# A decoder layer on one core: reordered waits, a negated minimum for the softmax, and a bias added at the eviction

### What is the reference?

```python
x = x + attn(layernorm(x))      # A: q, k, v, scores, softmax, output: each clipped to +-8, cut to 1/4096
x = x + xattn(layernorm(x), ctx)  # B
x = x + ffn(layernorm(x))       # C

def xattn(q, kv):
    scores = einsum(q @ Wq, kv @ Wk) * 64 ** -0.5
    return (softmax(scores) @ (kv @ Wv)) @ Wo + bo

def ffn(h):                      # for the two chosen experts k
    out += top_v[k] * (relu(h @ wi.T + (h @ A[k].T) @ B[k].T) @ wo.T)
```

### Which lines change?

- B's maximum of the scores and its scaling by -1/8 (`mx`, then `neg_max`) become one minimum: ScalarE scales q by -1/8 as it copies it, VectorE reduces with `min` straight into `neg_max`, and the exponential has scale -1.
- VectorE evicts B's projection with the bias added (`y_out` with `bias_b`), in slot 3. Before, ScalarE copied it and POOL had added the bias to x in slots 0 and 1. Only the last group keeps the old way.
- In B, VectorE applies the next norm ahead of the reductions of slots 5 and 6, and the high and low parts of the attention's output come ahead of those of the transposed norm in slot 7. TensorE projects ahead of the transposes in slot 0. For the first group the norm's second statistics move from slot 3 to slot 2, and A's last low parts come before B's transposed copies.
- At the way from B to C, the low-rank tile, the first two `c_expert0` and one `c_up` are done before the last projection of B, and ScalarE's last copy of B's projection moves behind the first hidden tile.
- `hid` has two buffers. The last group of C stands outside the loop and makes no norm for a group after it.
- POOL's preparation of weights waits once for `a_clip` in the first slot, and its parts are spread over five slots instead of four. POOL clips A's second half before it adds the first.

```diff
@@ gpsimd, start @@
             for part in LOW_ORDER[6:9]:
                 load_high(*part)
+            pool.wait_ge(a_clip, 2)
             for part in LOW_ORDER[3:5]:
                 make_low(*part)
...
@@ gpsimd b_slot @@
-                if s in (0, 1):
-                    b_add_bias(g, s)
...
@@ tensor b_slot @@
                 if s == 0:
+                    if not first:
+                        project((0, 1))
                     transposes()
                     b_block(g, s, "q")
-                    project((0, 1))
+                    if first:
+                        project((0, 1))
...
@@ tensor c_slot @@
-                if s == NF - 1:
+                if s == NF - 1 and not last:
                     normed_T(2 * G + g + 1, lambda: wait(pe, c_tlo, g + 1))
...
                 if s == 0 and first:
+                    pe.wait_ge(g_lb, 5)
+                    c_low_rank(0, 0, 0)
+                    c_up(0, 2)
                     b_slot(G, LAG, drain=True)
-                    pe.wait_ge(g_lb, 5)
...
@@ scalar b_slot @@
-                    nc.scalar.copy(q_sb[:, s % 2, :], one_ps[:, :]).then_inc(b_q, 1)
+                    nc.scalar.activation(q_sb[:, s % 2, :], one_ps[:, :], ACT.Copy, scale=-DH ** -0.5).then_inc(b_q, 1)
...
-                if s == LAG and not first:
-                    b_y_out(g)
...
@@ vector b_slot @@
+                if not drain and s in (5, 6):
+                    norm_apply(G + g + 1, (g + 1) % G, (ln_T, 2 * (G + g) + 2), (0, 1) if s == 5 else (2, 3))
                 if (not (first and s == 0)) and not (drain and s >= 1):
                     for hh in range(2):
                         wait(dve, b_S, 2 * n - 1 + hh)
                         half = slice(GB * hh, GB * hh + GB)
-                        V.reduce_max(mx[:, half], s_ps[hh][:, :].rearrange("p (a t) -> p a t", a=GB), AX).then_inc(b_mx, 1)
-                    for hh in range(2):
-                        half = slice(GB * hh, GB * hh + GB)
-                        wait(dve, b_mx, 2 * n - 1 + hh)
-                        V.tensor_scalar(neg_max[:, half], mx[:, half], -DH ** -0.5, None, ALU.mult).then_inc(b_nm, 1)
+                        V.tensor_reduce(neg_max[:, half], s_ps[hh][:, :].rearrange("p (a t) -> p a t", a=GB), AX,
+                                        ALU.min).then_inc(b_mx, 1)
...
+                if drain and s == LAG - 1:
+                    for up in range(2):
+                        c_expert0(0, up, up)
...
                     b_v_rows(g, s)
...
-                    if s in (1, 3):
+                    if s in (1, 2 if first else 3):
                         norm_stats(G + g + 1, (g + 1) % G, (0, 1) if s == 1 else (2, 3))
                     if s == 4:
                         norm_moments()
-                    if s in (5, 6):
-                        norm_apply(G + g + 1, (g + 1) % G, (ln_T, 2 * (G + g) + 2), (0, 1) if s == 5 else (2, 3))
-                    if first and s == LAG:
-                        y_out(G)
+                    if s == LAG:
+                        if first:
+                            y_out(G, bias_a, (a_pj, NP * G), a_z)
+                        else:
+                            if isinstance(g, int):
+                                dve.wait_ge(ld_bb, 16)
+                            y_out(g, bias_b, (b_pj, NP * g), b_z)
...
                     b_k_rows(g, s)
...
-                if s == NP - 1:
-                    xnT_low(G + g + 1)
...
                 if lagged:
                     wait(dve, b_ohi, n - LAG + 1)
                     V.tensor_tensor(oT_lo[:, :], o_ps[:, :], oT_hi[:, :].bitcast(F32), ALU.subtract).then_inc(b_olo, 1)
+                if s == NP - 1:
+                    xnT_low(G + g + 1)
```

More of the change, by code:

```diff
@@ L180, in build @@
         sem(n) for n in ("b_chi", "b_clo", "b_blk", "b_q", "b_k", "b_v"))
[L181 removed]
+    b_S, b_mx, b_e, b_rs, b_p, b_T = (sem(n) for n in ("b_S", "b_mx", "b_e", "b_rs", "b_p", "b_T"))
     b_pT, b_av, b_ohi, b_olo, b_pj = (sem(n) for n in ("b_pT", "b_av", "b_ohi", "b_olo", "b_pj"))
@@ L385, in a_slot @@
                     a_limited(g, 0)
+                if not first and s == 4:
+                    a_limited(g, 1)
                 if not first and s in (4, 5):
                     a_add_rows(g, s - 4)
-                if not first and s == 4:
-                    a_limited(g, 1)
                 if last and s == 6:
@@ L416, in _ @@
                         load_high(*part)
-                if s < 4:
-                    for part in LOW_ORDER[5 + (0, 3, 5, 7)[s]:5 + (3, 5, 7, 9)[s]]:
+                if s < 5:
+                    for part in LOW_ORDER[5 + (0, 1, 3, 5, 7)[s]:5 + (1, 3, 5, 7, 9)[s]]:
                         make_low(*part)
@@ L442, in b_add_bias @@
                 if j == 0:
[L443 to L446, removed]
+                    pool.wait_ge(ln_xn, G + g + 1)
+                    pool.wait_ge(ld_bb, 16)
                 for b in range(2):
@@ L557, in _ @@
             b_weights(NP * G - 1, 1)
+            for j in range(2):
+                b_add_bias(G - 1, j)
             pool.wait_ge(b_z, 2 * G)
-            pool.wait_ge(b_xb, 2 * G)
+            pool.wait_ge(b_xb, 2)
             nc.gpsimd.sem_inc(g_tick, 1)
@@ L564, in _ @@
                 nc.gpsimd.tensor_tensor(xx, xx, raw_b[:, j * TOK:(j + 1) * TOK], ALU.add).then_inc(b_x, 1)
-            for g in range(G):
+            for g in range(G - 1):
                 inv_std(2 * G + g + 1)
@@ L871, in c_up @@
             def c_up(g, s):
-                if isinstance(g, int):
+                if isinstance(g, int) and g == 0:
                     pe.wait_ge(*(((b_e, NP * G),) * 2 + ((b_pT, NP * G), (b_olo, NP * G)))[s % 4])
@@ L878, in c_up, with c_low_rank, c_slot @@
                 last.then_inc(c_u, 1)
+            def c_low_rank(g, p, n):
+                wait(pe, c_g0, n + 1)
+                if p == 0:
+                    wait(pe, c_tlo, g + 1)
+                pe.matmul(up_ps[p % 4][:, :], lb2T[:, p * P:(p + 1) * P], lowT[:, :], start=False, stop=True,
+                          skip_group_check=True).then_inc(c_u2, 1)
             for s in range(LAG):
                 b_slot(G, s, drain=True)
-            def c_slot(g, s, first=False, drain=False):
+            def c_slot(g, s, first=False, last=False, drain=False):
                 n = NF * g + s
-                if not drain and s > (1 if first else 0):
+                if not drain and s > (2 if first else 0):
                     c_up(g, s)
-                if s == NF - 1:
+                if s == NF - 1 and not last:
                     normed_T(2 * G + g + 1, lambda: wait(pe, c_tlo, g + 1))
[L890 to L897, removed]
+                if not (first and s < 2) and not (drain and s >= 1):
+                    c_low_rank(g, (s - 1) % NF, n - 1)
                 if not (first and s < 3):
@@ L921, in _ @@
                 c_slot(0, s, first=True)
-            with pe.Fori(1, G) as g:
+            with pe.Fori(1, G - 1) as g:
                 for s in range(NF):
                     c_slot(g, s)
+            for s in range(NF):
+                c_slot(G - 1, s, last=True)
             for s in range(3):
@@ L1008, in b_y_out @@
                 wait(act, b_pj, NP * g)
[L1009 to L1012, removed]
+                wait(act, b_x, 2 * g - 2)
                 for j in range(2):
@@ L1047, in b_slot @@
                     for hh in range(2):
-                        wait(act, b_nm, 2 * n - 1 + hh)
+                        wait(act, b_mx, 2 * n - 1 + hh)
                         for t in range(GB * hh, GB * hh + GB):
                             last = nc.scalar.activation(e_sb[:, (s - 1) % 2, t, :], s_ps[hh][:, (t % 4) * P:(t % 4 + 1) * P], ACT.Exp,
-                                                        bias=neg_max[:, t:t + 1], scale=DH ** -0.5,
+                                                        bias=neg_max[:, t:t + 1], scale=-1.0,
                                                         accum_out=sums[:, t:t + 1])
                     last.then_inc(b_e, 1)
-                if s == LAG and not first:
-                    b_y_out(g)
                 if merging and s in (3, 4, 5, 6):
@@ L1070, in b_slot @@
                     nc.scalar.copy(oT_hi[:, :], o_ps[:, :]).then_inc(b_ohi, 1)
+                if s == NP - 1 and not drain:
+                    xnT_high(G + g + 1)
                 if merging and s in (4, 5, 6, 7):
@@ L1080, in _, with c_low_high, c_slot @@
                     b_slot(g, s)
+            def c_low_high(g):
+                wait(act, c_t, g + 1)
+                nc.scalar.copy(lowT[:, :], low_ps[0:96, :]).then_inc(c_thi, 1)
             for s in range(LAG):
                 b_slot(G, s, drain=True)
-            def c_slot(g, s, first=False, drain=False):
+                if s == 0:
+                    c_low_high(0)
+            def c_slot(g, s, first=False, last=False, drain=False):
                 n = NF * g + s
-                if s == NF - 1:
```

(62 more changed lines are left out.)

23 lines of the change are left out of this document (10 added, 13 removed).

### Where does the old version spend its time?

How to read it: one execution, slowest core, us unless ns; L and a number is a source line. 1 busy time by engine, 2 the same in 40 slices (tenths; PEclk the granted TensorE clock), 3 DMA queues, 4 the chain that set the end, 5 groups by cost and what they waited for, 6 DMA issues and landing times.

```text
span 674.3 us, 16211 instructions
## 1 busy us (share of the span) xinstructions
PE 647.4 (96%) x5347; PEld 553.6 (82%) x5347; DVE 522.1 (77%) x1048; ACT 416.2 (62%) x1460; POOL 358.9 (53%) x762
## 2 busy tenths in 40 slices
PE   8899999999999999989999998999999998999997
PEld 4688888788887888777888887888888887888986
DVE  5888789788878888866777777877677757888886
ACT  3588788788868888776555566465555543434433
POOL 5995476655766676755486778455356632010110
PEclk9899999999999999999999999999999999999999
DMA  7944000000000000031100000000000000000000
GB/s 228 396 173 189 1 2 1 2 1 0 0 0 0 0 0 8 8 126 64 45 1 17 3 1 1 17 1 1 1 0 0 0 1 1 1 33 13 19 31 31
DMA packets 10404, 23.91 MB, mean 35 GB/s; under 512 B 1634, under 2 KB 6034, under 8 KB 9458
## 3 DMA queue, kind: packets, MB, share of 16 engines
q1 hardware_dynamic: 8050, 14.90, 6.4%
q0 software_dynamic: 1872, 7.87, 3.3%
q10 hardware_dynamic: 432, 0.52, 0.2%
HBM read 21.19 MB, written 2.10 MB: 35 GB/s over the span
## 4 chain that ended last, share of the span: by engine, by line
PE 49%; DVE 5%; ACT 3%; issue 3%; POOL 1%; DVEq 0%; ACTq 0%; POOLq 0%
PE bank L574 12%; PE bank L576 11%; PE bank L575 11%; PE bank L758 5%; PE bank L770 4%; PE bank L746 4%; PE bank L592 1%; PE bank L896 1%; DVE mx L1299 1%; PE bank L639 1%; DVE xnT_lo L1159 0%; DVE x_sb L1127 0%; DVE hid L1386 0%; POOL p_int L346 0%; ACT e_sb L1050 0%
## 5 line engine op out<-in xcount | busy, mean ns | idle before, releaser
L437 POOL TENSOR_SCALAR p_f<-e_sb,rsum 128x128 f32<-128x128 f32 x256 | 90.6, 376 | 100.9 <-DVE rsum L1341 100.9
L346 POOL TENSOR_SCALAR p_int<-e_sb,rsc 128x128 int16<-128x128 f32 x256 | 107.3, 437 | 6.3 <-issue 5.9
L1050 ACT ACTIVATE e_sb<-bank,neg_max 128x128 f32<-128x128 f32 x256 | 90.1, 385 | 4.4 <-DVE neg_max L1303 4.4
L947 ACT ACTIVATE sgn<-bank 128x512 bf16<-128x512 f32 x96 | 54.5, 605 | 36.5 <-PE bank L576 36.5
L962 ACT ACTIVATE e_sb<-si 128x128 f32<-128x128 int16 x256 | 76.1, 314 | 0.7 <-DVE si L1263 0.7
L1165 DVE SCALAR_TENSOR_TENSOR ri<-sgn,bank 128x512 int16<-128x512 bf16 x96 | 63.3, 684 | 13.6 <-ACT sgn L947 12.1
L1036 ACT COPY q_sb<-bank 128x512 f32<-128x512 f32 x32 | 18.8, 586 | 63.4 <-PE bank L576 63.4
L1050 ACT ACTIVATION_READ_ACCUMULATOR e_sb<-bank,neg_max 128x1 f32 x256 | 57.7, 225 | 0.0
L574 PE MATMUL bank<-xnT_hi,wqk_lo 128*128 128x512 f32 x128 | 53.5, 418 | 1.3 <-DVE ri L1165 1.3
L962 ACT ACTIVATION_READ_ACCUMULATOR e_sb<-si 128x1 f32 x256 | 52.6, 206 | 0.0
L341 POOL TENSOR_TENSOR rsc<-rsum,growth 128x8 f32<-128x8 f32 x32 | 7.0, 219 | 84.1 <-DVE rsum L1201 80.2
(11 more groups left out here) (158 smaller groups left out, 2195.9 us busy)
## 6 DMA issues: line engine op xcount, KB each, us to landing
wB_raw<-in_wB SPq DMA_DIRECT2D x1, 3072.0 KB, 14.5
wB_hi<-in_wB POOLq DMA_DIRECT2D x1, 3072.0 KB, 11.3
wqk_raw<-in_wqk SPq DMA_DIRECT2D x8, 256.0 KB, 6.2
out<-x_sb SPq DMA_DIRECT2D x8, 256.0 KB, 2.2
wqk_hi<-in_wqk POOLq DMA_DIRECT2D x7, 256.0 KB, 8.1
x_sb<-in_x SPq DMA_DIRECT2D x3, 512.0 KB, 19.8
wp_raw<-in_wp SPq DMA_DIRECT2D x1, 1024.0 KB, 14.3
wp_hi<-in_wp POOLq DMA_DIRECT2D x1, 1024.0 KB, 8.3
```

The costliest lines, as they stand in the source:

```text
L346: i = nc.gpsimd.tensor_scalar(p_int[:, half, t, :], e_sb[:, half, t, :], rsc[:, half, t:t + 1], -0.5, ALU.mult, ALU.add)
L437: i = nc.gpsimd.tensor_scalar(p_f[:, half, t, :], e_sb[:, half, t, :], rsum[:, half, t:t + 1], 0.0, ALU.mult, ALU.add)
L947: nc.scalar.activation(sgn[:, m % 2, :], proj_ps[m % 2][:, :], ACT.Sign).then_inc(a_sgn, 1)
L1050: last = nc.scalar.activation(e_sb[:, (s - 1) % 2, t, :], s_ps[hh][:, (t % 4) * P:(t % 4 + 1) * P], ACT.Exp, bias=neg_max[:, t:t + 1], sca ...
```

### How fast was the old version?

| | before |
|---|---|
| median of three runs | 677.7 us (676.95 to 677.73) |
| the profiled execution, time | 676.35 us |
| its span | 674.3 us |
| PE (TensorE) busy | 647.4 us, 96% |
| PEld (weight loads) busy | 553.6 us, 82% |
| DVE (VectorE) busy | 522.1 us, 77% |
| ACT (ScalarE) busy | 416.2 us, 62% |
| POOL (GpSimd) busy | 358.9 us, 53% |
| PE busy from 0 to 40 us | 33.70 us of 40 |
| PE busy from 40 to 240 us (two windows and 80 to 160) | 196.22 us of 200 |
| PE busy from 240 to 320 us | 75.93 us of 80 |
| PE busy from 340 to 500 us | 156.09 us of 160 |
| PE busy from 560 to 600 us | 37.08 us of 40 |
| PE busy from 640 us to the end | 29.77 us of 34.3 |

### Did it help?

The edit saved 2.4% of the run time.

| | before | after |
|---|---|---|
| median of four runs | 677.72 us (676.95 to 679.84) | 661.70 us (660.57 to 663.64) |
| ratio | | 0.9762, 95% interval 0.9727 to 0.9796 |
| the profiled execution, time | 676.35 us | 662.57 us |
| its span | 674.3 us | 660.7 us |

The kernel became 16.0 us faster; the forecast was 7.1 us.

The account below looks back on a forecast made before the run. TensorE was taken to bound the kernel, busy 647.4 of 674.3 us. Terms summed to 8.4 us saved less 1.3 lost, or 7.1 us, giving 670.6 us with a range of 667.5 to 674.2.

Parts of the forecast that it names:

- Holding POOL back at the start: Start: TensorE waits 2.68 us for VectorE while POOL works beside it; holding POOL back gives half, 1.3 us saved.
- The way from B to C: B to C: low-rank matmul and one up block fill TensorE's 1.41 and 1.21 us waits, VectorE's tiles earlier; 2.4 us saved.
- The scores' wait for k behind the norm in slot 6 of B: Slot 6 of B: scores wait 1.18 us for k behind VectorE's norm; the norm going ahead saves 1.1 us.
- The way from A to B: Way from A to B: statistics and low parts move off the waits, 0.8 us saved.
- The end: Last group of C: loses its transposes and VectorE's 1.28 us hold-up of the next hidden tile; 1.1 us saved.
- The group boundaries of B: Three boundaries of B: half a projection covers TensorE's wait of about 0.65 us for the transposed norm; 1.7 us saved.
- VectorE's eviction with the bias: Slot 3 of B: VectorE's 1.27 us projection work delays k and scores about 0.4 us in three groups; 1.3 us lost.
- the dropped scaling of the maximum: Scaling of B's scores' maximum: was hidden, so dropping it counts nothing.
- The slower case: B: slot 3 delays k 1.27 us, q similarly, three groups; boundaries 1 us more each, transitions give nothing: about 680.5 us.

### Why was the prediction too small?

The forecast was 670.6 us, in a range of 667.5 to 674.2; the kernel took 661.7 us, 16.0 us less than before. The direction was right, and so were most of the terms. The step that failed is the list of terms: the prediction summed TensorE's own longest waits, at the start, at the transitions, in B and at the end, and put the reordering of POOL's work in stage A, which is one clause of the change, at nothing without a word. That reordering gave 6.8 us. Two of its terms failed besides: the start was sized too small, and the gain at B's group boundaries did not come.

**The main cause, left out.** In slots 4 and 5 of groups 1 to 3 of A, POOL used to turn the first half of the projection into floats and add it (2.11 and 1.41 us) before it made `near`, the limited second half that VectorE's rounding of it (`zi`) reads, and VectorE, right behind q and k of slot 5, stood 3.47 us for `near`: 10.3 us in three groups. Making `near` first takes the wait away. In the kernel before, with that order alone changed, the three steps between scores shrank from 10.64, 10.63 and 10.53 us to 8.34, 8.35 and 8.35, and the time fell to 670.87 from 680.42 us; in the kernel after, with it alone put back, the three steps grew back to the same figures, and the time went to 670.11 us. The steps make that 6.8 us, nearly half of the measured 16.0. It was overlooked because I read TensorE's waits, and there no row names `near`: the wait is split into waits for the rounding of q, k and v (`ri`) and for the low part of the attention's output (`oT_lo`), of 0.4 to 0.6 us each. The Trainium skill, "PSUM — Partial Sum Buffer", section "Engine vs sequencer instructions", says that VectorE's queue is strictly first in, first out. The traces agree: `zi` waited, and the rounding of v behind it, which needed nothing from POOL, started only at 129.64 us, 0.6 us after `zi`.

**Holding POOL back at the start: counted 1.3 us, worth some 4 us.** The new preparation of the weights waits once for VectorE's first clippings, and its parts go over five slots. With it alone in the kernel before, the time fell by 4.2 us (2.3 to 6.2), though the two profiled executions differ by 0.7 us. Over eight traces the scores of slot 4 begin at 49.17, 50.40 and 54.05 us with the old preparation and at 46.33 to 48.48 us with the new one, 3.9 us earlier on average. I had sized the term from one trace, as half of one wait of 2.68 us, and the mechanism was in part another: the first clippings took 3.13 and 3.16 us beside POOL's subtractions in two traces of the old preparation, but 0.81 us in the third, where POOL happened to come later; that third one lost most, because TensorE stood 3.02 us for the rounded weights of the softmax, which POOL made behind parts of the preparation. The new preparation spreads these parts, and no row of its five traces has TensorE waiting for POOL there. How the 4 us divide between the wait and the spreading was not tested.

**What the sum lacked** is then 6.8 us for the order in A and some 3 us (1 to 5) for the start, less 1.5 us at B's group boundaries. The rest is within what executions of one kernel differ by.

The next four terms are read from the traces of the kernels before and after alone; none was tested by itself.

**The way from B to C: counted 2.4 us, measured 3.1 us.** TensorE's waits of 1.41 us before the last projection and of 1.21 us for an expert tile both went, and a little more. The kernel after has the low-rank matmul at 551.54 right behind the attention, and the expert tiles made ahead of it:

```profile
550.16 1.41 DVE L1287 TENSOR_SCALAR hid<-bank,top_sb 128x512 f32<-128x512 f32 x2
...
551.54 0.50 PE L884 MATMUL bank<-lowT,lb2T 96*128 96x512 f32 x1
```

**The scores' wait for k behind the norm in slot 6 of B: counted 1.1 us, measured 1.2 us.** **The way from A to B: counted 0.8 us, measured 1.2 us.** **The end: counted 1.1 us, measured 1.4 us;** the hidden tile follows its predecessor's low part with no transposed norm between:

```profile
651.47 0.75 DVE L1413 SCALAR_TENSOR_TENSOR hid<-relu,top_sb,hid 128x512 f32<-128x512 f32 x1
...
651.68 0.40 PE L884 MATMUL bank<-lowT,lb2T 96*128 96x512 f32 x1
```

**The group boundaries of B: counted 1.7 us, measured 0.2 us.** The prediction said that half a projection, moved ahead of the transposes, would cover the wait of 0.65 us for the transposed norm. It does, but in its old place it had covered ScalarE's copy of q. That wait is now 0.76 us long. With the half projection moved back alone, in the kernel after, the boundaries took no longer (8.62 to 8.75 us against 8.77 to 8.84), and the kernel 661.42 us.

**VectorE's eviction with the bias, the part that gives the change its name: counted 1.3 us lost, measured 1.46 us lost.** With ScalarE and POOL doing it again in an otherwise unchanged kernel after, the steps into slot 3 of B's groups took 7.80, 7.51 and 7.51 us in place of 8.10, 8.09 and 8.09; the time of 660.35 us is not clear of that of the kernel after by itself. So this part costs time; the rest of the change hides it. That the dropped scaling of the maximum gives nothing by itself was not tested alone.

**The slower case** does not add up: its terms are 1.27 us for k and as much for q in three groups, and 1 us at each of three boundaries, 10.6 us in all, against at most 3.5 us of savings left (k in slot 6, the start and the end). That makes some 685 us, not 680.5.

### What carries over to other kernels?

Read the waits of the engine that feeds the busiest one, not only those of the busiest one: a single wait of 3.5 us on VectorE appeared on TensorE as several small ones under other names. When one engine owes another a small result and itself a long piece of work, do the small result first. And before moving a block of work to cover a wait, look at what it covers where it stands: here it covered 0.76 us in the old place to gain 0.65 us in the new one.

### What did the runs show of the hardware?

VectorE's pair of int16 clippings took 3.13 us beside four subtractions of POOL that took 2.85 us, and 0.57 us where POOL made no subtraction beside it. The Trainium skill, "SBUF — State Buffer", section "SBUF: two separate sides", says that VectorE and GpSimd share a pair of ports under an exclusive lock, held for a whole instruction, for which the loser waits. The trace agrees in that the pair got longer by about as much as POOL was busy; it does not show the lock itself. One of the two clippings alone took 2.41 us, while POOL's subtractions took 0.71 us each on average, so it was lengthened by more than one of them lasts. Other work of VectorE beside the same subtractions was not always slower: the conversion of q took 1.56 us in one trace and 0.42 us in another.

A wait of TensorE early on can be followed by a lower clock, or not. In the kernel before TensorE waited 2.68 us at 21 to 24 us, and from 25 us the granted clock was 0.51, the lower of its two levels (1.2 GHz) for nearly all of the window; the block of scores in it took 2.08 us, against 1.16 us at 2.4 GHz. With the order alone changed it waited 2.70 us at the same place and kept its clock. With POOL's preparation put back in the kernel after it waited 3.02 us, until 35.99 us, and the clock was 0.75 on average from 34 to 40 us. The windows of these three kernels (window, its length, busy us of PE, PEld, DVE, ACT and POOL, granted clock, DMA share, GB/s):

```profile
25.00:28.50 3.50, 3.50 (x23) 2.88 (x23) 2.12 (x4) 2.29 (x11) 2.36 (x4) 0.51 1.12 379
```

```profile
25.00:28.50 3.50, 3.50 (x31) 3.01 (x30) 2.08 (x6) 2.46 (x11) 2.31 (x4) 1.00 1.07 381
```

```profile
34.00:40.00 6.00, 4.01 (x18) 3.27 (x19) 1.85 (x5) 1.70 (x3) 5.79 (x14) 0.75 0.96 409
```

The Trainium skill, "TensorE: Matmul & The Clock Gate", Part 1, gives 1.2 and 2.4 GHz as the two states of the clock gate. The rows agree: matmuls of 512 columns started 0.43 us apart in that stretch of the last kernel and 0.23 us apart at the full clock. How much of the spread between executions comes from the clock was not settled. In one measurement of the kernel before, six executions with a mean granted clock of 0.992 to 0.995 took 680.8 to 682.2 us and seven at 0.997 or more took 677.0 to 678.2 us; in another, all seven stood at 0.997 and took from 677.0 to 680.8 us.
